# A state-space layer and a mixture of experts on one core: how the first phase adds its residual, norms its rows and splits them and the shared weights into two halves

### Which function is being tuned?

```python
decays = sigmoid(x @ Wd + bd); inj = x @ Wi + bi
h = d * h + i                                  # along the 2048 tokens of a sequence
normed = (states - mean) * rsqrt(var + 1e-5) * gamma + beta
x = _layernorm(x + (normed + x))               # first phase ends here: y

gate = x @ Wg.T + routing_bias                 # 8 logits, top 4, softmax over them
out = _swiglu(x, Ws1, Ws2, Ws3)                # shared expert, H = 682
out = out + einsum('ebsd,bse->bsd', experts(x, W1, W2, W3), weights)
x = _layernorm(x + out)
```

### What does the change do?

The residual buffer `u` is first filled with beta/2 (a DMA from SBUF), and a DMA on GpSimd's queue then adds the tokens' x to it; the first reciprocal root is taken of four times the variance, so that the sum is half of what it was, and the second norm's epsilon is a quarter. The second norm is no longer VectorE's `tensor_scalar` into `yb`: ScalarE writes it (with scale and bias) into the sum buffer `y` itself, from which the high part and TensorE's transposes are taken. The low part of the rows is made on VectorE in one instruction. The shared weights' high part is made on ScalarE and their low part on VectorE, in place of three instructions on GpSimd. The scan starts from the last column of its own state tile, as the same sequence's scan two steps earlier left it, instead of a copied `carry`. The order of the work on TensorE and ScalarE inside a step changes a little, and the 16-bit rows of the shared blocks are loaded when the step that made them is done. In the pieces that are left out, buffers and semaphores are declared and the experts' waits lose one count.

```diff
-        work = sb("work", [P, 15, KD * TT], F32)
...
-        xt, dec, inj, st, u, zr, yb = ([v(2 * n + b) for b in range(B)]
-                                       for n, v in enumerate((kt, kt, kt, kt, jd, jd, jd)))
-        yT = kt(14)
+        xt, dec, inj, st, u, zr = ([v(2 * n + b) for b in range(B)]
+                                   for n, v in enumerate((kt, kt, kt, kt, jd, jd)))
+        yT = kt(12)
...
-        carry = sb("carry", [P, B, KD], F32)
+        start_state = sb("start_state", [P, 1], F32)
+        half_beta = sb("half_beta", [P, D], F32)
...
+        nm2 = sb("nm2", [P, JT], F32)
+        nb2 = [sb(f"nb2{b}", [P, JT], F32) for b in range(B)]
...
+        MP = MW // 4
+        pieces = [(a * MP, MP) for a in range(4)] + [(MW, DW // 2), (MW + DW // 2, DW // 2)]
+        UP_PIECES = 4
+
+        def parts_of(w, a, m):
+
+            return [(wa[w][:, i, a:a + m] if a < MW else w3[w][:, i, a - MW:a - MW + m]) for i in range(2)]
+
+        def whole(a, m):
+
+            return m if a + m < MW + DW else m - D
...
-            def load_residual(s):
+            def fill_residual(s):
                 if s >= B:
                     sp.wait_ge(first_normed, s - B + 1)
-                sp.dma_start(u[s % B], x_tok[tok(s):tok(s) + TT, :].rearrange("(j p) d -> p j d", p=P))\
-                    .then_inc(x_loaded[s % B], 16)
+                sp.dma_start(u[s % B], half_beta[:, :].unsqueeze(1).to_broadcast([P, JT, D]))\
+                    .then_inc(u_filled[s % B], 16)
+
+            def step_of(i):
+
+                return B * (i % (NS // B) // JB) + i // (NS // B)
 
             load_turned(0)
             sp.dma_start(sm[:, 0:OW], small[:, 0:OW]).then_inc(small_loaded, 16)
             load_turned(1)
-            load_residual(0)
-            load_residual(1)
             load_turned(2)
+            sp.wait_ge(half_beta_ready, 1)
+            fill_residual(0)
+            fill_residual(1)
             for s in steps:
                 if B <= s + 1 < NSTEP:
-                    load_residual(s + 1)
+                    fill_residual(s + 1)
                 if s + AHEAD + 1 < NSTEP:
                     load_turned(s + AHEAD + 1)
                 if s == 1:
                     fill_spare()
                 if s == EARLY:
+                    sp.wait_ge(y_low_ready, step_of(0) + 1)
                     load_shared(0, 0, early_slot(0))
 
-            sp.wait_ge(y_low_ready, NSTEP)
             for i in range(1, S1):
+                sp.wait_ge(y_low_ready, step_of(i) + 1)
                 load_shared(i, i, early_slot(i))
...
             t = Tally(pool, pool_steps)
 
-            def rstd(mv, rs, mv_sem, s, rs_sem):
-
-                pool.wait_ge(mv_sem, s + 1)
-                t.add(pool.tensor_scalar(ve[:, :], mv[:, :, 1], 1.0, LN_EPS, ALU.mult, ALU.add))
-                t.wait()
-                t.add(pool.tensor_tensor(rs[:, :], ve[:, :], neg_half[:, :], ALU.pow))
-                t.wait()
-                pool.sem_inc(rs_sem, 1)
-
-            def residual(s):
+            def rstd1(s):
 
                 b = s % B
-                pool.wait_ge(x_doubled, s + 1)
-                pool.tensor_tensor(u[b], u[b], beta.unsqueeze(1).to_broadcast([P, JT, D]), ALU.add)\
-                    .then_inc(residual_ready, 1)
-
-            def low_rows(s):
+                pool.wait_ge(moments1_ready, s + 1)
+                t.add(pool.tensor_scalar(ve[:, :], mv1[b][:, :, 1], 4.0, 4.0 * LN_EPS, ALU.mult, ALU.add))
+                t.wait()
+                pool.tensor_tensor(rs1[b][:, :], ve[:, :], neg_half[:, :], ALU.pow).then_inc(rstd1_ready, 1)
+
+            def rstd2(s):
 
                 b = s % B
-                g0 = tok(s) // P
-                pool.wait_ge(y_high_ready, s + 1)
-                pool.wait_ge(y_scaled, s + 1)
-                pool.tensor_tensor(y_hl[:, g0:g0 + JT, 1, :], low_room[:, :, :], y_hl[:, g0:g0 + JT, 0, :],
-                                   ALU.subtract).then_inc(y_low_ready, 1)
-
-
-            MP = MW // 4
-            pieces = [(a * MP, MP) for a in range(4)] + [(MW, DW // 2), (MW + DW // 2, DW // 2)]
+                pool.wait_ge(moments2_ready, s + 1)
+                if s >= B:
+                    pool.wait_ge(y_ready, s - B + 1)
+                pool.wait_ge(rstd1_ready, s + 1)
+                t.add(pool.tensor_scalar(ve[:, :], mv2[b][:, :, 1], 1.0, LN_EPS / 4.0, ALU.mult, ALU.add))
+                t.add(pool.tensor_scalar(nm2[:, :], mv2[b][:, :, 0], -1.0, 1.0, ALU.mult, ALU.mult))
+                t.wait()
+                t.add(pool.tensor_tensor(rs2[b][:, :], ve[:, :], neg_half[:, :], ALU.pow))
+                t.wait()
+                pool.tensor_tensor(nb2[b][:, :], nm2[:, :], rs2[b][:, :], ALU.mult).then_inc(rstd2_ready, 1)
+
+            def add_x(s):
+
+                b = s % B
+                pool.wait_ge(u_filled[b], 16 * (s // B) + 16)
+                pool.dma_start(u[b], x_tok[tok(s):tok(s) + TT, :].rearrange("(j p) d -> p j d", p=P),
+                               accum_op=ALU.add).then_inc(x_loaded[b], 16)
 
             def fetch(n):
 
                 pool.dma_start(stage[:, :], wpack[n]).then_inc(weights_loaded, 16)
-
-            def parts_of(w, a, m):
-
-                return [(wa[w][:, i, a:a + m] if a < MW else w3[w][:, i, a - MW:a - MW + m]) for i in range(2)]
 
             def high_part(t, w, a, m):
                 t.add(pool.tensor_scalar(parts_of(w, a, m)[0], stage[:, a:a + m], WS, 1.0, ALU.mult, ALU.mult))
@@ -537,38 +552,25 @@
             def low_part(t, w, a, m):
                 hi, lo = parts_of(w, a, m)
 
-                full = m if a + m < MW + DW else m - D
+                full = whole(a, m)
                 t.add(pool.tensor_tensor(lo[:, 0:full], stage[:, a:a + full], hi[:, 0:full], ALU.subtract))
                 if full < m:
                     t.wait()
                     t.add(pool.tensor_tensor(lo[0:R2, full:m], stage[0:R2, a + full:a + m], hi[0:R2, full:m],
                                              ALU.subtract))
 
-            residual(0)
             fetch(0)
+            pool.tensor_scalar(half_beta[:, :], beta, 0.5, 1.0, ALU.mult, ALU.mult).then_inc(half_beta_ready, 1)
+            add_x(0)
+            add_x(1)
             for s in steps:
-                b = s % B
-                rstd(mv1[b], rs1[b], moments1_ready, s, rstd1_ready)
-                if s + 1 < NSTEP:
-                    residual(s + 1)
-
-                if 1 <= s <= len(pieces):
-                    if s == 1:
-                        pool.wait_ge(weights_loaded, 16)
-                    high_part(t, SH, *pieces[s - 1])
-                rstd(mv2[b], rs2[b], moments2_ready, s, rstd2_ready)
-                if s:
-                    low_rows(s - 1)
-                if 1 <= s <= len(pieces):
-                    low_part(t, SH, *pieces[s - 1])
-                    if s == 4:
-                        t.wait()
-                        pool.sem_inc(up_weights_ready, 1)
-                    if s == len(pieces):
-                        t.wait()
-                        pool.sem_inc(weight_set_ready, 1)
-                        fetch(1)
-            low_rows(NSTEP - 1)
+                rstd1(s)
+                if B <= s + 1 < NSTEP:
+                    add_x(s + 1)
+                rstd2(s)
+                if s == len(pieces):
+                    pool.wait_ge(shared_low_ready, len(pieces) + 1)
@@ -657,12 +658,12 @@
         def _(act):
             act.wait_ge(small_loaded, 16)
 
-            def acts(s):
+            def acts(s, ms=range(KD)):
 
                 b = s % B
                 if s >= B:
                     act.wait_ge(states_ready, 2 * (s - B) + 2)
-                for m in range(KD):
+                for m in ms:
                     act.wait_ge(products_ready, 4 * s + 2 * m + 1)
                     act.activation(dec[b][:, m, :], psA[:, 2 * m, :], ACT.Sigmoid, bias=bd[:, m:m + 1])\
                         .then_inc(products_read, 1)
@@ -670,40 +671,49 @@
                     act.activation(inj[b][:, m, :], psA[:, 2 * m + 1, :], ACT.Identity, bias=bi[:, m:m + 1])\
                         .then_inc(products_read, 1)
 
-            def copies(s, rest=True):
+            def normed(s):
 
                 b = s % B
                 g0 = tok(s) // P
+                act.wait_ge(rstd2_ready, s + 1)
+                for j in range(JT):
+                    last = act.activation(y[:, g0 + j, :], zr[b][:, j, :], ACT.Identity,
+                                          scale=rs2[b][:, j:j + 1], bias=nb2[b][:, j:j + 1])
+                last.then_inc(y_ready, 1)
                 act.wait_ge(y_ready, s + 1)
-                act.activation(y_hl[:, g0:g0 + JT, 0, :], yb[b], ACT.Copy, scale=XS).then_inc(y_high_ready, 1)
-                if s:
-                    act.wait_ge(y_low_ready, s)
-                act.activation(low_room[:, :, :], yb[b], ACT.Copy, scale=XS).then_inc(y_scaled, 1)
```

(164 more changed lines are left out.)

### What did one profiled run look like?

The page is one execution under the profiler, slowest core; times in us unless marked ns, Lnnn a source line. Parts: engine busy times, 40 slices in busy tenths (PEclk is TensorE's granted clock), DMA queues, the critical chain, the costliest instruction groups (busy, mean ns, idle before and its releaser), DMA issues.

```text
span 1153.0 us, 27065 instructions
## 1 busy us (share of the span) xinstructions
PE 1026.8 (89%) x8784; PEld 870.8 (76%) x8785; DVE 616.7 (53%) x1604; ACT 500.1 (43%) x1262; POOL 585.9 (51%) x514
## 2 busy tenths in 40 slices
PE   7676697996999999997899998999977999999985
PEld 3443476885888888886788886888865888888864
DVE  4999888742454445443345344444436444344676
ACT  3444253432444445443344443444433444444454
POOL 3566663366694667302306006036668671566661
PEclk9888779998999999999899999999988999999998
DMA  6311132234425443412314212416752763666674
GB/s 201 124 57 35 28 96 97 71 104 114 131 66 180 141 133 111 128 46 49 107 48 117 54 44 48 121 46 147 110 92 53 111 108 67 96 101 108 82 138 105
DMA packets 163515, 109.99 MB, mean 95 GB/s; under 512 B 113261, under 2 KB 155760, under 8 KB 162289
## 3 DMA queue, kind: packets, MB, share of 16 engines
q0 software_dynamic: 26256, 55.22, 21.4%
q1 hardware_dynamic: 114944, 32.33, 13.8%
q10 hardware_dynamic: 22240, 21.50, 5.6%
HBM read 47.09 MB, written 40.96 MB: 76 GB/s over the span
## 4 chain that ended last, share of the span: by engine, by line
PE 60%; DVE 18%; DMA 9%; issue 6%; ACT 3%; POOL 2%; SPq 1%; ACTq 1%; DVEq 0%; POOLq 0%
PE psA L863 40%; PE psB L886 17%; DMA rows_by_place<-y_rows,place 3%; DMA y_sum<-rows_by_place,place 3%; PE psB L891 3%; DVE work L1007 3%; DVE work L958 2%; DMA row_weights<-rows_by_place 2%; DVE g_lo L1156 2%; DVE work L988 1%; DVE g L1147 1%; DVE work L978 1%; DVE g_hi L1156 1%; DVE stat L993 1%; DVE stat L970 1%
## 5 line engine op out<-in xcount | busy, mean ns | idle before, releaser
L863 PE MATMUL psA<-xb,work 128*128 128x256 f16 x3960 | 449.5, 275 | 34.9 <-issue 21.3
L1147 DVE SCALAR_TENSOR_TENSOR g<-psA,sil 128x256 f32<-128x256 f32 (+1 forms) x510 | 207.8, 414 | 467.5 <-ACT sil L714 459.8
L863 PEld LDWEIGHTS psA<-xb,work 128*128 128x128 f16 x3960 | 389.8, 99 | 86.4 <-issue 37.7
L714 ACT ACTIVATE sil<-psA 128x256 f32<-128x256 f32 (+1 forms) x510 | 187.1, 373 | 325.7 <-PE psA L863 283.4
L630 POOL DMA_INDIRECT y_sum<-rows_by_place,place x128 | 199.1, 1556 | 123.7 <-DMA y_sum<-rows_by_place,place 82.3
L720 ACT ACTIVATE g_hi<-g 128x256 f16<-128x256 f32 (+1 forms) x510 | 206.3, 405 | 60.8 <-DVE g L1147 57.3
L886 PE MATMUL psB<-work,g_hi 128*128 128x256 f16 x1320 | 222.7, 274 | 9.1 <-DVE g_lo L1156 8.8
L1156 DVE TENSOR_TENSOR g_lo<-g,g_hi 128x256 f16<-128x256 f32 (+1 forms) x425 | 206.9, 487 | 11.1 <-ACT g_hi L720 6.5
L886 PE MATMUL psB<-work,g_lo 128*128 128x256 f16 x660 | 180.9, 274 | 0.0
L604 POOL DMA_INDIRECT rows_by_place<-y_rows,place x128 | 124.4, 972 | 110.2 <-DMA rows_by_place<-y_rows,place 67.5
L534 POOL TENSOR_SCALAR work<-stage 128x704 f16<-128x704 f32 (+1 forms) x48 | 42.6, 888 | 234.4 <-PE psB L891 233.8
(11 more groups left out here) (134 smaller groups left out, 815.6 us busy)
## 6 DMA issues: line engine op xcount, KB each, us to landing
stage<-wpack POOLq DMA_DIRECT2D x9, 2176.0 KB, 9.0
rows_by_place<-eb ACTq DMA_DIRECT2D x63, 256.0 KB
work<-xT SPq DMA_DIRECT2D x8, 512.0 KB, 4.5
work<-x_tok SPq DMA_DIRECT2D x8, 512.0 KB, 3.6
out<-y_sum ACTq DMA_DIRECT2D x5, 512.0 KB, 3.8
rows_by_place<-y_rows,place POOLq DMA_INDIRECT x128, 2.5
y_sum<-rows_by_place,place POOLq DMA_INDIRECT x128, 4.0
xb<-rows_by_place SPq DMA_TRANSPOSE x120
```

The costliest lines, as they stand in the source:

```text
L714: act.activation(sil[r0:r0 + n, c % SLOTS, 0:T], psA[0:n, c % HVS, 0:T], ACT.Silu, scale=1.0 / (XS * WS)).then_inc(silu_ready, 1)
L863: last = pe.matmul(dst, W[:, ws, k, ci, :], xb[slot][:, KD * xs_ + k, 0:T], start=(k == 0 and n == 0), stop=(k == KD - 1 and n == 2))
L1147: dve.scalar_tensor_tensor(g32[0:n, c % SLOTS, 0:T], src, 1.0 / (XS * WS), sil[r0:r0 + n, c % SLOTS, 0:T], ALU.mult, ALU.mult).then_inc(ga ...
```

### What were the times without the change?

| | before |
|---|---|
| median of 3 runs | 1166.04 us (1156.34 to 1170.83) |
| profiled execution, its own time | 1154.77 us |
| its span | 1153.0 us |
| mean granted TensorE clock | 0.955 of full speed |
| busy: PE, DVE, ACT, POOL | 1026.8, 616.7, 500.1, 585.9 us |
| chain that ended last: PE, DVE, DMA | 60%, 18%, 9% of the span |

### What was expected?

VectorE was taken to pace the first phase, TensorE close behind after the change. A step of 18.2 - 8.4 + 2.1 = 11.9, taken as 12.7 us, gives 33 us over six intervals: 1166 - 33 = 1133, predicted 1134 us (1120 to 1149).

### Did it help?

Faster: a run takes 3.7% less time than it did.

| | before | after |
|---|---|---|
| median of the first 4 runs each | 1164.13 us (1156.34 to 1170.83) | 1119.70 us (1115.98 to 1128.11) |
| ratio, 95% interval | | 0.9631 (0.9548 to 0.9713) |
| profiled execution, its own time | 1154.77 us | 1128.11 us |
| its span | 1153.0 us | 1126.4 us |
| busy: PE, DVE, ACT, POOL | 1026.8, 616.7, 500.1, 585.9 us | 1015.1, 572.4, 497.6, 549.2 us |

What follows compares the result with a forecast made beforehand.

Steps and rivals of the forecast that it cites:

- Direction and main cause: First phase: VectorE sets the pace; without GpSimd's large work its shared passes run at quiet length; faster by over 2%: 0.77.
- The terms taken off and added: VectorE's step in the first phase: 8.4 us taken off, 2.1 us added, from 18.2 to 11.9 us.
- new passes: VectorE, each step: an added 1024-wide low-half pass of 1.2 us and a 704-wide weight pass of 0.9 us.
- What sets the new step: First phase: VectorE at 11.9 us, TensorE close behind at perhaps 11.6, handovers through ScalarE; step taken as 12.7 us.
- The second norm taken off VectorE: VectorE, each step: the second norm leaves, saving 4.38 us; the same instructions took 1.38 us beside an idle GpSimd.
- The sum: First phase, steps 1 to 7: six intervals, each from 18.2 to 12.7 us, give 33 us.
- The start: Start of the first phase: about even, as residual fill and adding DMA come in but two carry copies go.
- The gain is passed on: After the first phase: routing and shared blocks follow on the last rows, so the 33 us gain passes on whole.
- The time: Whole kernel: 1166 - 33 = 1133 us, predicted as 1134 us, 1120 to 1149 us eight times in ten.
- The chain of normed rows and transposes through ScalarE: First phase, rival: this chain with gates sets a step of some 18.5 us; with later start about 1172 us.
- The clock: First phase, half-way case: TensorE held at the 0.64 of the late window, steps near 15 us, 1147 us.
- The adding DMA: First phase, rival: the residual's adding DMA sets a step of some 18.5 us; with later start about 1172 us.

Runs made afterwards that it cites:

- second pair of traces: Kernel before and changed kernel, both unchanged, each run once more for another trace: 1154.46 us before, 1122.16 us after.

### Why was the prediction right, and where a step of it was wrong?

- **Direction and main cause: right.** It said that VectorE sets the pace of the first phase, and that without GpSimd's wide work the passes of VectorE run at their quiet lengths. In the kernel before, the second norm of a step took VectorE 4.38 us and the longer of two scans 3.3 us; alone they take 1.38 and 1.28. With GpSimd's passes cut to four columns and every instruction of VectorE left in place (its results are other ones), a step fell from 18.2 to 12.1 us and the kernel took 0.955 of the time before (0.948 to 0.963). That is the main cause of the outcome: GpSimd's wide work beside VectorE, now gone. It is more than the whole change gives in such a step, 18.2 to 13.3 us.
- **The Trainium skill states the mechanism**, SBUF — State Buffer, "Who interferes with whom": a VectorE instruction with two inputs in SBUF contends with a GpSimd instruction that reads SBUF, and one with at most one such input does not, outside the 2-port modes, in which VectorE takes the port pair that it shares with GpSimd. The traces agree: beside weight passes of GpSimd, put back on it for trial, the residual pass (two SBUF inputs) stretched from 1.65 to 2.62 us, while the norm statistics, which read PSUM alone, stayed at 1.43 us beside a 1.51 us pass. The second norm, which stretched most, has one wide input in SBUF; whether it ran in such a mode no run here shows.
- **The terms taken off and added: right.** Expected of a step were a scan of 1.3 us, a residual pass of 1.7, new passes of 1.2 and 0.9 us; measured were 1.28, 1.65, 1.20 and 0.87. (The 1.2 us did not follow from the working given for it: four times 0.35 us is 1.4.) VectorE's step was put at 11.9 us; it is 11.29 us busy, and with the order on ScalarE changed, as below, a step is 11.3 us.
- **What sets the new step: wrong.** It put a step at 12.7 us, with TensorE at 11.6 us of work close behind VectorE and some loss between the two. A full-clock step in the middle is 13.3 us, and neither engine's work makes it: TensorE works 10.6 us and stands 2.7 us, once a step, for normed rows that ScalarE writes only after a sigmoid that itself waits for TensorE's products. With the normed rows put first on ScalarE the step is 11.3 us and the kernel takes 1104.5 us, not 1119.7. That the mean of the six intervals, 11.6, 13.3 three times, 14.7 and 10.2 us, comes to just the 12.7 us of the forecast is luck; in a second execution it was 13.3 us.
- **The second norm taken off VectorE: counted at 4.38 us, worth nothing here.** Its own work is 1.38 us, the other 3.0 us were GpSimd's doing, and behind the sigmoid its new place makes TensorE's wait. With the norm back on VectorE and all else of the change kept, a step is 12.7 us and the kernel takes 1118.6 us, the same. Only with the normed rows first on ScalarE does the move pay: 11.3 against 12.7 us, its own 1.4 us.
- **The sum.** The six intervals between step 1 and step 7 were to give 33 us and gave 32.0, in a second pair of traces 28.9. The start was called even, as the wait for the adding DMA would stand against the carry copies that go, and up to the first residual pass it is: the pass starts at 29.39 instead of 29.00 us, after 2.1 us of waiting for that DMA in place of a carry copy of 2.1 us. But the start gave 2.2 us all the same (1.5 in the second pair), because the first step too is rid of the second norm, 1.4 us, and of the wait for its root, 1.2. The gain is passed on, as was said: 33.9 us at the last rows and 34.6 us when the experts begin, in the second pair 30.1 and 33.7.
- **The time.** The predicted 1134 us is 14 us above the measured 1119.7, which lies 0.3 us under the stated range of 1120 to 1149 us. Of the 14 us the traces account for some 2 us (34.6 for 33). Most of the rest is the base: the 33 us were read in an execution of 1154.8 us and taken off a median of 1166 us. Taken off the execution they come from, they give 1122 us, and the second traced execution of the changed kernel took 1122.2. Why the first runs before were up to 1170.8 us is open; of seven later ones, three took 1151.6 to 1153.6 us at a mean granted TensorE clock of 0.953 to 0.956, and four 1160.1 to 1167.3 us at 0.946 to 0.951.
- **The feared ways out.** The chain of normed rows and transposes through ScalarE, feared as a step of 18.5 us, did set the step, but at 13.3 us. The clock did cost something: one step of after at a granted 0.88 lasted 14.7 us instead of 13.3, with the transposes at 1.97 us instead of 1.09. TensorE had stood 2.7 us for the normed rows just before, as it had in the full-clock steps ahead of it. In the kernel before, the clock stood at 0.84 over three steps of 18.1 us each and cost nothing, as VectorE, busy 50.4 of the 54.4 us, set the pace. The adding DMA landed after 6.0 us in the median, and VectorE waited for it only in the first step (timeline of after):

```profile
29.39 1.67 DVE L996 SCALAR_TENSOR_TENSOR work<-work,rs 128x256 f32<-128x256 f32 x4 [2.12 <-DMA work<-x_tok]
```

### What carries over to other kernels?

Before moving an instruction off the pacing engine, compare its length in the trace with the same instruction where the neighbour is idle: 4.38 against 1.38 us said that the neighbour's work had to go and not the norm. When a pacing engine is relieved, the next limit can be an order and not an engine, as the 2.7 us a step were here: look in each engine's program for something early that stands behind a wait for the very engine that needs it.

### What did the hardware show that was not expected?

The holding-up goes both ways: GpSimd's root helper over 4 columns takes 1.06 us when VectorE's 1.20 us low-half pass has just begun, and 0.19 us elsewhere in the same step (lines of after, below). The next two helpers took 1.05 and 1.60 us, where they take 0.20 and 1.02 us in the first step. So the roots were late, 71.29 - 67.04 = 4.3 us from VectorE's moments to the last scale. In the full-clock steps of the changed kernel nothing waited for them, but with the normed rows put first on ScalarE, ScalarE waited 12.1 us for them in four steps.

```profile
60.82 0.19 POOL L519 TENSOR_SCALAR ve<-mv 128x4 f32<-128x4 f32 x1 [2.84 <-DVE mv L980]
...
66.95 1.20 DVE L1014 SCALAR_TENSOR_TENSOR y_rows<-y_sum,y_rows 128x1024 f16<-128x1024 f32 x1
67.14 1.06 POOL L530 TENSOR_SCALAR ve<-mv 128x4 f32<-128x4 f32 x1 [3.75 <-DVE mv L1007]
```
